# Attention gate and routed experts on one core: the last routing group in two, tile counts by thresholds, and the order of VectorE's weight splitting

## What was changed

The last routing group of four row groups becomes two of two, each with its own `classes`, `class_sums`, `rank` and `places`; before, only its one-hot matrices were built in two parts. On VectorE the first of these steps now stand between the last `chosen` calls, and `compare(1)` stands behind them. The tiles of each expert are counted by comparing its row count with 16 thresholds and adding up, where they were counted by adding 127 and shifting by 7. In the expert stage, `w12_low(t + 1, 0)` now stands behind the subtraction that writes the low part of the hidden rows; and the second half of expert 1's W1 and W2 is split within tile 0 on ScalarE and VectorE, where it was split ahead of tile 0.

```diff
-GROUPS = ((0, 4), (4, 4), (8, 4), (12, 4))
+GROUPS = ((0, 4), (4, 4), (8, 4), (12, 2), (14, 2))
-TABLES = ((0, 0, 4), (1, 4, 4), (2, 8, 4), (3, 12, 2), (3, 14, 2))
...
 # ScalarE, tile(t)
                 w3_high(t, e, 0)
-                if t > 0:
-                    w12_high(t + 1, 1)
+                w12_high(t + 1, 1)
...
             mT_evac(0)
             w12_high(1, 0)
-            w12_high(1, 1)
...
 # VectorE, end of the routing
             chosen(G - 3)
+            classes(3)
+            class_sums(3)
             weight_scale()
             chosen(G - 2)
+            places(3)
+            chosen(G - 1)
+            classes(4)
+            class_sums(4)
             compare(1)
-            chosen(G - 1)
-            classes(3)
-            class_sums(3)
             number(1)
+            places(4)
             compare(2)
-            places(3)
             number(2)
...
-            then(eng.tensor_scalar(room[:, :], bank[1][:, 0:E], float(P - 1), None, ALU.add))
-            then(eng.tensor_scalar(filled[:, :], room[:, :], 7, None, ALU.arith_shift_right))
-            then(eng.tensor_scalar(ntile[:, :], filled[:, :], 1.0, None, ALU.max))
+            then(eng.tensor_tensor(cmp_n[:, :, :], bank[1][:, 0:E, None].to_broadcast([P, E, NTHR]),
+                                   thr[:, None, :].to_broadcast([P, E, NTHR]), ALU.is_gt))
+            then(eng.tensor_reduce(ntile[:, :], cmp_n[:, :, :], AX.X, ALU.add))
+            then(eng.tensor_scalar(ntile[:, :], ntile[:, :], 1.0, None, ALU.max))
...
 # VectorE, tile(t)
                 if t > 0:
-                    w12_low(t + 1, 0)
                     eng.wait_ge(s_hT, t)
                     eng.tensor_tensor(hT[1 - r][:, 1, :], bank[6][:, 0:HC * P], hT[1 - r][:, 0, :], ALU.subtract).then_inc(s_hl, 1)
                 if t < NT:
                     if t == 0:
                         low_rows(1)
+                    else:
+                        w12_low(t + 1, 0)
                     w3_low(t, e, 0)
...
                     if t > 0:
                         low_rows(t + 1)
-                        w12_low(t + 1, 1)
+                    w12_low(t + 1, 1)
...
             w12_low(1, 0)
-            w12_low(1, 1)
...
 # TensorE, end of the routing
             router(G - 2)
+            rank(3)
             router(G - 1)
             warm(wide, WARM_RANK)
             table(0)
-            rank(3)
+            rank(4)
             counts()
```

More of the change, by code:

```diff
@@ L187, in build @@
         cnt = sb("cnt", [P, E])
-        room = sb("room", [P, E], I32)
-        filled = sb("filled", [P, E], I32)
+        cmp_n = sb("cmp_n", [P, E, NTHR])
         ntile = sb("ntile", [P, E])
@@ L473, in weights_by_class @@
                 shape = [P, g1 - g0, E]
-                eng.wait_ge(s_oh, (NG - 1, NG)[part])
+                eng.wait_ge(s_oh, (NG - 2, NG)[part])
                 eng.wait_ge(s_w1, part + 1)
@@ L730, in _ @@
             eng.wait_ge(s_et, 1)
-            eng.wait_ge(s_tab, len(TABLES))
+            eng.wait_ge(s_tab, NG)
             eng.wait_ge(s_winv, 2)
@@ L815, in places, with ring, compare @@
                 eng.tensor_copy(qf[:, cols], qi[:, cols]).then_inc(s_rqf, 1)
-            def ring(j):
-                q, g0, m = TABLES[j]
+            def ring(q):
+                g0, m = GROUPS[q]
                 i0 = g0 % TPB * TOPK
[L821 to L827, removed]
+                return oh_r[min(q, 3)][:, :, i0:i0 + m * TOPK], oh_c[min(q, 3)][:, :, i0:i0 + m * TOPK], slice(g0 * TOPK, (g0 + m) * TOPK)
+            def compare(q):
+                by_row, by_tile, cols = ring(q)
+                shape = [P, P, GROUPS[q][1] * TOPK]
                 ring_free(eng, q)
@@ L832, in compare, with number @@
                 eng.tensor_tensor(by_tile, steps8[:, :, 0:shape[2]], qf[:, None, cols].to_broadcast(shape), ALU.is_equal).then_inc(s_ohc, 1)
[L834 to L838, removed]
+            def number(q):
+                by_row, _, cols = ring(q)
+                g0, m = GROUPS[q]
+                eng.wait_ge(s_ohp, q + 1)
                 eng.tensor_tensor(by_row, by_row, tok16[:, g0:g0 + m, :].rearrange("p g k -> p (g k)")[:, None, :].to_broadcast(
@@ L1115, in counts, with table @@
                 mm.then_inc(s_cntp, 1)
[L1117 to L1122, removed]
-                else:
-                    eng.wait_ge(s_ohr, j - NUMBERED + 1)
-                eng.wait_ge(s_ohc, j + 1)
+            def table(q):
+                g0, m = GROUPS[q]
+                i0, a = g0 % TPB * TOPK, min(q, 3)
+                if q < NUMBERED:
+                    eng.wait_ge(s_ohn, TPB * (q + 1))
+                else:
+                    eng.wait_ge(s_ohr, q - NUMBERED + 1)
+                eng.wait_ge(s_ohc, q + 1)
                 for c in range(i0, i0 + m * TOPK):
-                    mm = eng.matmul(bank[5][:, 0:P], oh_c[q][:, :, c], oh_r[q][:, :, c], start=(j == 0 and c == 0),
-                                    stop=(j == len(TABLES) - 1 and c == i0 + m * TOPK - 1), skip_group_check=True)
-                tabled.append(j)
+                    mm = eng.matmul(bank[5][:, 0:P], oh_c[a][:, :, c], oh_r[a][:, :, c], start=(q == 0 and c == 0),
+                                    stop=(q == NG - 1 and c == i0 + m * TOPK - 1), skip_group_check=True)
+                tabled.append(q)
                 mm.then_inc(s_tab, 1)
```

## The computation

```python
# x: (4, 512, 512), ctx: (4, 512, 128); E = 8 experts, H = 352, TOP_K = 2
p = layernorm(x)
kv = ctx @ W_k.T + b_k
out = einsum('bij,bjd->bid', p, kv)
sim = einsum('bid,bjd->bij', out, kv) * 512 ** -0.5
sim = (sim - mean(sim)) * rsqrt(var(sim) + 1e-6) * gamma + beta
x = x + softmax(sim)

n = layernorm(x)
scores = n @ Wg.T                       # 8 scores for each of 2048 tokens
topk_s, topk_i = top_k(scores, 2)
w = softmax(topk_s) spread over the 8 experts
y = 0
for e in range(8):
    h = silu(n @ W1[e].T) * (n @ W2[e].T)
    y = y + w[..., e:e + 1] * (h @ W3[e].T)
out = x + y
```

## Baseline

| what | value |
|---|---|
| median of the timed executions | 374.03 us |
| profiled execution, its own time | 373.96 us |
| its span in the profile | 371.8 us |
| TensorE matmul busy | 351.3 us (94%) |
| VectorE busy | 250.3 us (67%) |
| ScalarE busy | 264.4 us (71%) |
| GpSimd busy | 175.5 us (47%) |
| mean granted clock of TensorE | 0.977 |

### One profiled run, no edit

The page is one execution under the profiler, slowest core; times in us unless marked ns, Lnnn a source line. Parts: engine busy times, 40 slices in busy tenths (PEclk is TensorE's granted clock), DMA queues, the critical chain, the costliest instruction groups (busy, mean ns, idle before and its releaser), DMA issues.

```text
span 371.8 us, 8177 instructions
## 1 busy us (share of the span) xinstructions
PE 351.3 (94%) x2284; PEld 230.1 (62%) x2284; DVE 250.3 (67%) x554; ACT 264.4 (71%) x451; POOL 175.5 (47%) x243
## 2 busy tenths in 40 slices
PE   8999999998989999999999999999999999999980
PEld 7555676777656555566666666666666666666640
DVE  2367688978979999976565666656565747475740
ACT  2478999995999899957575757566666666666640
POOL 2134846778631546544444435363535454545331
PEclk9999999999669999999999999999999999999997
DMA  6999999999730344445454545445454545453524
GB/s 217 416 412 409 333 417 416 357 341 396 236 89 0 59 86 63 82 87 91 81 89 85 85 89 84 89 74 100 70 104 66 104 69 107 63 99 70 87 32 53
DMA packets 21944, 57.70 MB, mean 155 GB/s; under 512 B 4816, under 2 KB 4944, under 8 KB 20368
## 3 DMA queue, kind: packets, MB, share of 16 engines
q0 software_dynamic: 8736, 20.61, 32.0%
q1 hardware_dynamic: 12016, 30.30, 21.5%
q10 hardware_dynamic: 1152, 6.29, 4.6%
HBM read 38.25 MB, written 18.94 MB: 154 GB/s over the span
## 4 chain that ended last, share of the span: by engine, by line
PE 76%; DVE 5%; DMA 5%; issue 4%; ACT 4%; POOL 3%; POOLq 1%; SPq 1%; ACTq 0%; DVEq 0%
PE bank L1297 37%; PE bank L1333 20%; PE bank L1288 4%; DMA Wp<-in_w 3%; PE bank L1317 3%; PE bank L1154 3%; PE bank L1085 2%; PE bank L1200 1%; DMA out<-kvj_s,sidx 1%; PE bank L1174 1%; PE bank L1127 1%; ACT Wp L646 1%; DVE Wp L870 1%; PE bank L1183 1%; POOL rstd L439 1%
## 5 line engine op out<-in xcount | busy, mean ns | idle before, releaser
L1032 DVE SCALAR_TENSOR_TENSOR stage<-W,w3sc,stage 128x512 f16<-128x512 f16 x117 | 84.2, 748 | 6.1 <-ACT stage L698 6.1
L1333 PE MATMUL bank<-stage,n_s 128*128 128x512 f16 (+1 forms) x351 | 82.2, 379 | 4.7 <-issue 3.3
L698 ACT ACTIVATE stage<-W,w3sc 128x512 f16 x117 | 80.1, 718 | 0.0
L1297 PE MATMUL bank<-Wp,kvg_s 128*128 x480 | 78.2, 312 | 0.9 <-DVE kvg_s L1038 0.9
L1297 PE MATMUL bank<-Wp,kv_s 128*128 x456 | 74.3, 312 | 0.4 <-DVE kv_s L1038 0.4
L1048 DVE TENSOR_TENSOR n_s<-bank,n_s 128x384 f16<-128x384 f32 x39 | 21.7, 557 | 68.2 <-ACT n_s L713 68.2
L1297 PEld LDWEIGHTS bank<-Wp,kvg_s 128*128 128x128 f16 x480 | 46.7, 98 | 26.7 <-issue 1.8
L1297 PEld LDWEIGHTS bank<-Wp,kv_s 128*128 128x128 f16 x456 | 44.3, 98 | 25.4 <-issue 2.1
L539 POOL DMA_INDIRECT out<-oT_s,sidx x20 | 32.1, 1606 | 57.0 <-ACT oT_s L729 53.4
L518 POOL DMA_INDIRECT ng_s<-n_table,gidx x39 | 43.2, 1108 | 32.1 <-POOL wm L532 22.7
L1333 PEld LDWEIGHTS bank<-stage,n_s 128*128 128x128 f16 (+1 forms) x351 | 33.8, 97 | 38.9 <-issue 6.1
(11 more groups left out here) (198 smaller groups left out, 529.4 us busy)
## 6 DMA issues: line engine op xcount, KB each, us to landing
Wp<-in_w SPq DMA_DIRECT2D x8, 1408.0 KB, 10.3
W<-in_w ACTq DMA_DIRECT2D x8, 768.0 KB, 7.3
stage<-in_xT SPq DMA_DIRECT2D x4, 1024.0 KB, 8.9
W<-in_x SPq DMA_DIRECT2D x12, 256.0 KB, 9.7
out<-W SPq DMA_DIRECT2D x12, 256.0 KB, 8.8
n_table<-n_s SPq DMA_DIRECT2D x8, 256.0 KB, 7.8
n_table<-x_s SPq DMA_DIRECT2D x8, 256.0 KB, 7.7
stage<-in_x SPq DMA_DIRECT2D x4, 256.0 KB, 8.7
```

The source lines that it names most:

```text
L698: eng.activation(w3p[t % 2][:, c * D:(c + 1) * D], W3[:, bass.ds(e * W3N + c * D, D)], ACT.Copy, scale=w3sc[:, bass.ds(e, 1)]).then_inc(s_ ...
L1032: eng.scalar_tensor_tensor(w3p[r][:, W3N + c * D:W3N + (c + 1) * D], W3[:, bass.ds(e * W3N + c * D, D)], w3sc[:, bass.ds(e, 1)], w3p[r][:, ...
L1297: mm = eng.matmul(bank[2 * which + r][:, 0:H], n_, w_, start=(c == 0 and k == 0), stop=(c == DC - 1 and k == 2))
L1333: mm = eng.matmul(ybank(t - 1)[:, :], h_, w_, start=(c == 0 and k == 0), stop=(c == HC - 1 and k == 2))
```

## Timing with the edit

The changed kernel takes 376.19 us (375.98 to 376.65, 4 runs) beside 374.12 us for the kernel before (373.96 to 374.31). The medians differ by 2.07 us. The forecast was 375.1 us with a range up to 375.9, so the direction was right and the size about half of what came. The profiled execution took 376.33 us, with a span of 374.6 us.

The account below looks back on a forecast made before the run. The prediction gave each of three stretches its own limit, with VectorE limiting weight splitting; losses of 0.1 + 0.5 + 0.2 + 0.4 = 1.2 us, rounded down to 1.1, gave 375.1 us, range 374.2 to 375.9.

Parts of the forecast that it names:

- The loop in the splitting tiles: Weight-splitting tiles: VectorE waits for ScalarE's copy of the hidden rows, 7.07 us a tile instead of 6.96, four tiles losing about 0.1 each.
- The outcome that the forecast named for the other side: Expert stage: low_rows still in time, TensorE's wait gone for six tiles at up to 0.4 us, about 372.0 us; faster 0.15.
- What limited those tiles before: Weight-splitting tiles before the change: VectorE is the limit, not TensorE, idling only some 0.2 us of 6.96, before low_rows.
- The half split of expert 1: Tiles 0 and 1: tile 1 starts about 0.5 us sooner, but w12_low delays low_rows(2); tile 2 starts near 123.9, not 123.35.
- The routing tail: End of routing: tile list 0.8 us later from one more set of places and classes on VectorE; 0.1 us kept.
- ScalarE's slack: Before the first tile: ScalarE, squaring W3 until 109.82 us, absorbs most of the tile list's 0.8 us delay.
- The threshold count: Routing tail: counting tiles by thresholds costs about 0.2 us, ends ahead of the table products, and adds nothing.
- The sum: Whole kernel: losses of 0.1, 0.5, 0.2 and 0.4 give 1.2 us, rounded down to 1.1 for overlap at instruction ends.

## Afterwards

### Why the prediction had the direction right and the size wrong

The main cause of the measured 2.07 us is that VectorE's weight splitting was put where TensorE waits behind it, and the larger part of that is the second half of expert 1. With the expert stage's edits alone the kernel took 376.34 us beside 374.49 (ratio 1.0065), with the routing edits alone 374.71 (1.0009). By the traces the expert stage costs 1.76 us: 0.99 from tile 0 to tile 2 and 0.77 from tile 2 to tile 8. The clock has no part in that: with the expert stage's edits alone the traced execution had the low clock for as long as the kernel before (13.7 us), and its span was 1.7 us longer.

**The loop in the splitting tiles: right.** The forecast said that VectorE would now wait for ScalarE's copy of the hidden rows, that `low_rows` would come later, and that a tile would take 7.07 us where it took 6.96. It takes 7.11: from one hidden subtraction to the next, VectorE waits 0.29 us for the copy, and TensorE 0.65 us for `low_rows`. In the forecast's terms: `low_rows` to the start of the copy 3.37 us (forecast 3.39), from there to the subtraction 0.52 (0.45), subtraction to `low_rows` 3.22 (3.23). The outcome that the forecast named for the other side, `low_rows` still in time and 372.0 us, did not come, as `low_rows` starts 3.22 us behind the subtraction where it was 1.84. With the move of `w12_low` alone, the tiles take 7.11 us too and the kernel 375.05 us (ratio 1.0026). With one 0.66 us step of W3 splitting taken out of that loop, and the work unchanged, the tiles went back to 6.96 us and the kernel to 374.06 us beside 374.57, of which 0.30 us was gained ahead of tile 2. The forecast had 0.6 us for tiles 2 to 6, the trace 0.77.

**What limited those tiles before: wrong.** The forecast called VectorE the limit before the change, with some 0.2 us idle. The tile that went back to 6.96 us shows the limit: there as before, `low_rows` starts only when ScalarE has finished its copy of the turned rows, which stands behind the hidden copy and three weight steps in ScalarE's list. The loop runs through TensorE and ScalarE. VectorE had slack beside it. In the new order the round through VectorE's subtraction, TensorE and ScalarE's hidden copy is 0.15 us longer than it and sets the tile. This step had no term in the forecast's sum.

**The half split of expert 1: right in kind, mis-sized.** Tile 1 does start 0.5 us sooner, as forecast (0.53 in the trace). The forecast then put tile 2 0.5 us late; it is 0.99 us late. The step that failed is the price of moving `w12_low(1,1)`, 1.6 us of VectorE, from where it stood. It had stood in time in which VectorE has nothing else: in the changed kernel VectorE is idle for 0.96 us ahead of `low_rows(1)`. Moved into tile 0 it delays everything that VectorE does in tiles 0 and 1. With this move alone TensorE waits 0.65 us for the half split and 2.04 us for the low part of the hidden rows, and tile 2 starts 1.25 us later than in the kernel before; the other move gives 0.27 us back there.

**The routing tail: mis-sized.** The forecast had the token list 0.8 us late and 0.1 us of it left after ScalarE's slack. The list is 1.43 us late against the last router scores (`tabT` copied 12.90 us after the second-last router product starts, before 11.47), and 0.67 us is left: the slack took 0.76 us, near the 0.7 that was assumed. What made the list later was that `chosen(G - 1)` now has VectorE's whole remaining list behind it: counted from the second-last router product, it starts 2.78 us later (before 2.55), but the last table products 8.91 us later (before 7.50). The clock adds to this. TensorE's clock had fallen to 1.2 GHz in the last router product, which took 1.65 us (two together took 1.91 at 2.4 GHz), and VectorE waited 0.55 us for it. Before, `compare(1)` stood in that place. So 0.67 us is the price in an execution in which the clock fell early. In the timing the routing edits alone cost 0.2 us, interval -0.3 to 1.0, and in their three executions with the highest mean clock (0.973 to 0.976) they took 373.70, 374.25 and 374.56 us, about what the kernel before takes (374.49).

**The threshold count: right.** It ended ahead of the table products: VectorE waited 0.22 us for them before copying the list, before 0.41.

**The sum.** Forecast 0.1 + 0.5 + 0.2 + 0.4, rounded down to 1.1 us; by the trace 0.67 + 0.99 + 0.77 is 2.43 us, by the timing 2.07. Each of the three terms was too small; none had the wrong sign. By the timing the miss lies in the expert stage: its edits alone cost 1.85 us, where 1.1 was forecast.

What stays open is how much of the timed loss goes with the clock. Of 21 executions of the changed kernel, the six with a mean granted clock of 0.973 or more had a median of 375.64 us, the 15 below it one of 376.57 us; the kernel before shows no such difference (374.50 and 374.49 us in 27 executions). No run shows which of the two is the cause of the other. With the half split alone the timed executions were 2.3 us longer than before, their mean granted clock 0.965, while the traced one at 0.974 shows 1.25 us. There eight matmuls without use in TensorE's wait brought the ratio from 1.0071 to 1.0048, with overlapping intervals; in the changed kernel they brought nothing (1.0073, without them 1.0059).

### What to carry to other kernels

An instruction that fills an engine's wait is free where it stands; before moving it elsewhere, look at what that engine waits for once it is gone, and at what then queues behind it in its new place. When three engines hand a tile round, write down each loop from one hand-over to the same one in the next tile with its waits: taking a wait off one loop (here 0.43 us of TensorE) brings nothing if a second one is as long (6.96 us through ScalarE) and the reordering makes a third one longer (7.11 us through VectorE). To test such a loop, move an instruction out of it and keep the work the same.

### What the hardware did that was not expected

TensorE's clock falls in the routing tail at another time in each execution, though what TensorE runs up to that point is the same. The view of windows gives PE busy time, count, the granted clock (1.00 is 2.4 GHz, 0.50 is 1.2 GHz), and two figures on DMA that play no part here. In the kernel before:

```profile
94.00:95.00 1.00, 0.90 (x5) 1.00 1.01 399
95.00:97.00 2.00, 2.00 (x33) 0.50 1.04 395
```

In the kernel with the half split alone and the matmuls without use, whose TensorE list is the same up to tile 1, the clock was already down:

```profile
93.00:95.00 2.00, 2.00 (x10) 0.50 1.01 408
95.00:98.00 3.00, 3.00 (x36) 0.50 1.04 396
```

In both TensorE was idle for 0.8 to 0.9 us ahead of the last `turn_n` (91.17 and 91.47 us), and from there to the fall it was idle for 0.1 us at most. The last two router products show the cost, timeline of TensorE. Before:

```profile
91.66 1.91 PE L1200 MATMUL bank<-wg_s,nT_s 128*128 128x8 f32 x16
```

In that kernel:

```profile
91.96 2.66 PE L1197 MATMUL bank<-wg_s,nT_s 128*128 128x8 f32 x16
```

Yet with the old routing the way from there to tile 0 took 19.58 to 19.60 us in six executions, with the early fall or the late one: `compare(1)` filled VectorE's wait, and even in the last kernel `chosen(G - 1)` starts without one. With the new routing it took 20.26, 20.27 and 20.81 us, in three executions that all had the early fall and the low clock for 17.1 us. A late fall was traced with the new routing only where `rank(3)` and `places(3)` stood behind the last scores; there it took 19.71 us. An order that leaves nothing to do while TensorE finishes is exposed to the clock; one with spare work in that place is not. The timed executions agree: those of the routing edits alone are longer where the mean granted clock is lower, those of the kernel before are not.

The page "TensorE: Matmul & The Clock Gate" of the Trainium skill, section "Part 1: The HAM clock gate", says of the clock's rise that the window in which activity is judged is free-running and does not begin with the kernel, and that the point of the transition varies for that reason. By that statement the point of a fall would vary too, and these traces agree: it came between about 92.5 and 95 us with one and the same list of work.
